# Two mixtures of experts: a table of tokens built by one-hot products instead of a scatter of rows

**Profiler page.** The page is one execution under the profiler, slowest core; times in us unless marked ns, Lnnn a source line. Parts: engine busy times, 40 slices in busy tenths (PEclk is TensorE's granted clock), DMA queues, the critical chain, the costliest instruction groups (busy, mean ns, idle before and its releaser), DMA issues. The chain is left out here.

```text
span 2674.9 us, 39115 instructions
## 1 busy us (share of the span) xinstructions
PE 1720.8 (64%) x10679; PEld 1195.5 (45%) x10679; DVE 1012.7 (38%) x2657; ACT 682.5 (26%) x1604; POOL 737.4 (28%) x982
## 2 busy tenths in 40 slices
PE   6999635469955399925827702886000898995794
PEld 2444312236624399922506302885000345663783
DVE  2555466445434222266774401332222104553100
ACT  4455303423320044302200100332000542222041
POOL 1000000014303322271003774223775003320324
PEclk9999767688755599956955756998555996565587
DMA  2600032000020177610000114997111000000073
GB/s 100 196 1 1 9 134 74 5 0 0 0 47 20 52 215 227 195 41 11 1 0 25 44 46 138 337 347 233 44 44 43 16 0 1 0 0 0 22 261 100
DMA packets 211664, 202.58 MB, mean 76 GB/s; under 512 B 24745, under 2 KB 183852, under 8 KB 211231
## 3 DMA queue, kind: packets, MB, share of 16 engines
q1 hardware_dynamic: 152825, 123.72, 15.7%
q0 software_dynamic: 26368, 60.47, 7.0%
q10 hardware_dynamic: 32384, 17.37, 2.1%
HBM read 152.25 MB, written 50.10 MB: 76 GB/s over the span
## 5 line engine op out<-in xcount | busy, mean ns | idle before, releaser
L2177 POOL DMA_INDIRECT slots_in<-moe_xtok,moe_slot x168 | 176.0, 1047 | 220.8 <-DVEq L2253 168.9
L2504 POOL DMA_INDIRECT gather_got<-slots_out,moe_slot x168 | 182.1, 1084 | 84.8 <-issue 50.6
L2457 DVE COPY experts_xT<-experts_x_ps 128x512 f32<-128x512 f32 (+1 forms) x68 | 42.7, 629 | 344.8 <-PE experts_x_ps L2346 344.8
L2363 PE MATMUL experts_up_ps<-experts_xT,experts_w 128*128 128x128 f32 x1088 | 142.2, 286 | 33.1 <-DMA experts_w<-in_L_ffn_W 25.5
L592 POOL TENSOR_TENSOR att_km<-a_k,att_head_mask 128x360 f32<-128x360 f32 x128 | 98.8, 793 | 201.4 <-PE att_vT_ps L700 200.6
L2363 PEld LDWEIGHTS experts_up_ps<-experts_xT,experts_w 128*128 128x128 f32 x1088 | 131.5, 198 | 41.6 <-issue 18.0
L2517 PE MATMUL gather_back<-ident,gather_mix 120*128 120x120 f32 x24 | 6.4, 421 | 208.1 <-DVEq L2550 208.1
L226 ACT ACT_TABLE_LOAD x11 | 14.1, 1283 | 474.1 <-PEq L77 474.1
L2346 PE MATMUL experts_x_ps<-ident,experts_rows 128*128 128x128 f32 x240 | 39.1, 282 | 138.7 <-DMA experts_rows<-slots_in 138.7
L2301 POOL DMA_DIRECT2D experts_w<-in_L_ffn_W x120 | 65.0, 541 | 213.6 <-issue 213.6
L1585 PE MATMUL expert_y_ps<-expert_w,expert_hid 128*90 128x128 f32 x1024 | 123.5, 274 | 0.0
(11 more groups left out here) (465 smaller groups left out, 3795.1 us busy)
## 6 DMA issues: line engine op xcount, KB each, us to landing
expert_w<-in_L_ffn_w SPq DMA_DIRECT2D x128, 256.0 KB, 3.4
experts_w<-in_L_ffn_W SPq DMA_DIRECT2D x104, 192.0 KB, 4.8
experts_w<-in_L_ffn_W POOLq DMA_DIRECT2D x104, 192.0 KB, 5.2
slots_in<-zeros SPq DMA_DIRECT2D x1, 13312.0 KB, 49.7
experts_rows<-slots_in SPq DMA_DIRECT2D x52, 256.0 KB, 5.9
slots_out<-experts_y ACTq DMA_DIRECT2D x52, 256.0 KB, 4.9
sink_gates<-gate_rows SPq DMA_DIRECT2D x6, 1920.0 KB, 8.3
experts_w<-in_L_ffn_W POOLq DMA_DIRECT2D x16, 514.0 KB, 4.4
```

The costliest lines, as they stand in the source:

```text
L2177: pool.indirect_dma_start(out=slots_in, out_offset=bass.IndirectOffsetOnAxis(ap=s.slot[:, j, t:t + 1], axis=0), in_=s.xtok[:, j, :], in_of ...
L2363: mm = pe.matmul(out, w[r][:, b, f * P:(f + 1) * P], xT[p][:, b * P:(b + 1) * P], start=True, stop=True)
L2504: pool.indirect_dma_start(out=got[i % 2][:, q, t, :], out_offset=None, in_=slots_out, in_offset=bass.IndirectOffsetOnAxis(ap=s.slot[:, QT ...
```

**Timings so far.**

| | before |
|---|---|
| median of 3 runs | 2682.61 us (2672.71 to 2684.97) |
| profiled execution | 2676.36 us |
| span in the profile | 2674.9 us |
| TensorE (PE) busy | 1720.8 us, 64% |
| VectorE (DVE) busy | 1012.7 us, 38% |
| ScalarE (ACT) busy | 682.5 us, 26% |
| GpSimd (POOL) busy | 737.4 us, 28% |
| mean granted clock of TensorE | 0.734 |

**Computes.**

```python
def _L2_ffn_ref(hidden_states, Wr, sWg, sWu, sWd, Wg, Wu, Wd):   # E = 64, K = 6, NS = 2
    for e in range(NS):
        shared = shared + _swiglu_ffn(x, sWg[e], sWu[e], sWd[e])
    logits = x @ Wr
    probs = jax.nn.softmax(logits, axis=-1)
    top_w, top_i = jax.lax.top_k(probs, K)
    top_w = top_w / jnp.sum(top_w, axis=-1, keepdims=True)
    gate = jnp.zeros((N, E), dtype=x.dtype).at[jnp.arange(N)[:, None], top_i].set(top_w)
    for e in range(E):
        routed = routed + _swiglu_ffn(x, Wg[e], Wu[e], Wd[e]) * gate[:, e:e + 1]
    out = (shared + routed + x).reshape(B, S, d)

def _L3_ffn_ref(x, Wr, br, W1, b1, W2, b2):                      # E = 8, TOP_K = 1
    router_logits = xf @ Wr + br
    topk_logits, topk_idx = jax.lax.top_k(router_logits, TOP_K)
    topk_gates = jax.nn.softmax(topk_logits, axis=1)
    for e in range(E):
        h = jax.nn.relu(xf @ W1[e] + b1[e])
        oe = h @ W2[e] + b2[e]
        mask = (idx_k == e)[:, None]
        out = out + jnp.where(mask, gate_k * oe, 0.0)
```

**Change tried.**

`choose_experts` and `dispatch` become one part, `choose`. It writes the rows of all tokens to memory in their own order (`token_rows`). For every tile and choice, VectorE makes a one-hot of the place within a block (120 x 128), GpSimd one of the block (120 x 200, or 120 x 32), multiplied by the token's number plus one; the products of the two add up in one bank of PSUM to a table, place by block, of token numbers. The experts fetch each block's rows by a column of that table with an indirect DMA on GpSimd. SyncE loads the weights (ScalarE a quarter of them in the mixture of 64). The blocks are 200 and 32, the loops over chunks and groups are written out, and the buffer `slots_in` is smaller.

```diff
-        def _(pool):
-            for j in range(NTT):
-                if j % QT == 0:
-                    pool.wait_ge(slots_ready, j // QT + 2)
-                for t in range(TOP):
-                    pool.indirect_dma_start(out=slots_in, out_offset=bass.IndirectOffsetOnAxis(ap=s.slot[:, j, t:t + 1], axis=0),
-                                            in_=s.xtok[:, j, :], in_offset=None, bounds_check=s.blocks * P - 1,
-                                            oob_is_err=False).then_inc(stored, 16)
-            pool.wait_ge(stored, 16 * NTT * TOP)
...
         @block.gpsimd
         def _(pool):
...
-                for b in range(BY_POOL):
-                    weights(pool, n, b, r, w_in_pool[r])
...
+            for n in range(GROUPS):
+                if n >= RING:
+                    pool.wait_ge(x_turned, n - RING + 1)
+                for b in range(G):
+                    at = n * G + b
+                    pool.indirect_dma_start(out=rows[n % RING][:, b, :], out_offset=None, in_=token_rows,
+                                            in_offset=bass.IndirectOffsetOnAxis(ap=s.index[:, at:at + 1], axis=0)
+                                            ).then_inc(rows_in[n % RING], 16)
 
         @block.sync
         def _(sp):
...
-                sp.dma_start(rows[r][:], slots_in[ts(n, G * P), :].rearrange("(b p) d -> p b d", p=P)).then_inc(rows_in[r], 16)
...
+            for n in range(GROUPS):
+                if n >= RING:
+                    sp.wait_ge(y_done, n - RING + 1)
+                for b in range(BY_SP):
+                    weights(sp, n, b, w_in[n % RING])
...
+def choose(nc, k, name, Wr, br, s, src, token_rows, shared=None):
...
+        def _(pool):
...
+            for j in range(NTT):
+                if j % QT == 0:
+                    pool.wait_ge(blk_ready, j // QT + 1)
+                if j >= RB:
+                    pool.wait_ge(turned, j - RB + 1)
+                for t in range(TOP):
+                    one = pool.tensor_scalar(in_blk[j % RB][:, t, :], iota_b[:], blk[:, j, t:t + 1], tok[:, j:j + 1],
+                                             ALU.is_equal, ALU.mult)
+                one.then_inc(in_ready, 1)
...
+            def turn(i):
+                for j in range(QT * i, QT * (i + 1)):
+                    pe.wait_ge(pos_ready, j + 1)
+                    pe.wait_ge(in_ready, j + 1)
+                    for t in range(TOP):
+                        mm = pe.matmul(inv_ps[0:R, 0:NB], at_pos[j % RB][:, t, :], in_blk[j % RB][:, t, :],
+                                       start=(j == 0 and t == 0), stop=(j == NTT - 1 and t == TOP - 1))
+                    mm.then_inc(turned, 1)
...
+            places(0)
+            for i in range(NLC):
+                if i + 1 < NLC:
+                    places(i + 1)
+                for e in range(SH):
+                    up(i, e)
+                    if e > 0:
+                        down(i, e - 1)
+                turn(i)
+                if SH:
+                    down(i, SH - 1)
...
+        def _(dve):
...
+                for q, j in enumerate(js):
+                    if j >= RB:
+                        dve.wait_ge(turned, j - RB + 1)
+                    dve.tensor_tensor(at_pos[j % RB][:], iota_r[:].unsqueeze(1).to_broadcast([TT, TOP, R]),
+                                      pos[:, q, :].unsqueeze(2).to_broadcast([TT, TOP, R]), ALU.is_equal).then_inc(pos_ready, 1)
+                if TOP > 1:
+                    wide = lambda x: x.unsqueeze(2).to_broadcast([TT, QT, TOP, E])
+                    dve.wait_ge(ex_ready, i + 1)
+                    dve.tensor_tensor(mine[:], wide(kp[:]), top[:, :, 0:TOP].unsqueeze(3).to_broadcast([TT, QT, TOP, E]), ALU.is_equal)
+                    dve.drain()
+                    dve.tensor_tensor(mine[:], mine[:], wide(ex[:, at, :]), ALU.mult)
+                    dve.drain()
+                    dve.tensor_reduce(s.gate[:, at, :], mine[:], AX_X, ALU.add)
+                    dve.drain()
+                if SH:
+                    cols = slice(i * LC, (i + 1) * LC)
+                    dve.tensor_tensor(k.h[:, cols], k.h[:, cols], src[:, cols], ALU.add)
+                    for e in range(SH):
+                        dve.wait_ge(silu_done, SH * i + e + 1)
+                        if SH * i + e > 0:
+                            dve.wait_ge(y_done, SH * i + e)
+                        dve.tensor_tensor(hid[:], act_g[:], u_ps[:, 0:LC], ALU.mult).then_inc(hid_ready, 1)
+                    dve.wait_ge(y_done, SH * (i + 1))
+                    dve.tensor_tensor(k.h[:, cols], k.h[:, cols], y_ps[:, 0:LC], ALU.add).then_inc(y_read, 1)
...
+            dve.wait_ge(turned, NTT)
+            dve.tensor_scalar(s.index[:], inv_ps[0:R, 0:NB], -1.0, 0.0, ALU.add, ALU.max)
```

More of the change, by code:

```diff
@@ L1966 @@
 TOP3, GROUP3 = 1, 2
[L1969 to L1991, removed]
@@ L1994, in choose_experts @@
[L1994 to L2027, removed]
-        def _(pool):
[L2029 to L2054, removed]
-            for j in range(NTT):
[L2056 to L2114, removed]
-                if soft:
-                    dve.tensor_tensor(s.gate[:, ts(i, QT), :], best[:, :, 0:TOP],
-                                      total_r[:].unsqueeze(2).to_broadcast([TT, QT, TOP]), ALU.mult)
-                for q in range(QT):
-                    dve.tensor_tensor(oh[:, q, :, :], s.iota[:].unsqueeze(1).to_broadcast([TT, TOP, E]),
-                                      bestf[:, q, :].unsqueeze(2).to_broadcast([TT, TOP, E]), ALU.is_equal)
-                dve.drain()
-                dve.tensor_reduce(s.both[:, ts(i, QT), :], oh[:].rearrange("p q t e -> p q e t"), AX_X, ALU.add)
-                dve.drain()
-            dve.drain().then_inc(chosen, 1)
-            dve.wait_ge(counted, 2)
-            dve.tensor_copy(count[:], tot_ps[:, 0:E])
-            dve.drain()
-            dve.tensor_tensor(over[:], count[:].unsqueeze(2).to_broadcast([TT, E, MOST_BLOCKS]),
-                              fill[:].unsqueeze(1).to_broadcast([TT, E, MOST_BLOCKS]), ALU.is_gt)
-            dve.drain()
-            dve.tensor_reduce(taken[:], over[:], AX_X, ALU.add)
-            dve.drain().then_inc(taken_ready, 1)
-            dve.wait_ge(taken_turned, 2)
-            dve.tensor_copy(takenT[:], lt_ps[:, 0:TT]).then_inc(takenT_ready, 1)
-            dve.wait_ge(first_done, 2)
-            dve.tensor_tensor(end[:], taken[:], tot_ps[:, 0:E], ALU.add)
-            dve.tensor_scalar(s.first[:], tot_ps[:, 0:E], float(P), None, ALU.mult)
-            dve.drain()
-            for w in range(spans):
-                dve.tensor_scalar(passed_end[:, w, :], end[:], number[:, w:w + 1], None, ALU.is_le)
-            dve.drain()
-            dve.tensor_reduce(owner[:], passed_end[:], AX_X, ALU.add)
-            dve.drain()
-            dve.tensor_scalar(owner[:], owner[:], float(E - 1), None, ALU.min)
-            dve.drain().then_inc(owner_ready, 1)
-            dve.wait_ge(owner_turned, 2)
-            dve.tensor_copy(s.table[:], row_ps[0:1, 0:s.blocks])
@@ L2266, in block_experts @@
-def block_experts(nc, k, name, s, W, B2, slots_in, slots_out):
+def block_experts(nc, k, name, s, W, B2, group, act_weights, token_rows, slots_out):
     relu = B2 is not None
-    G, GROUPS = s.group, s.blocks // s.group
+    G, GROUPS = group, s.blocks // group
     HID = (W.shape[2] // P) // 2 if relu else 1
@@ L2285, in block_experts @@
         y_ps = [c.ps(f"y_ps{p}", [P, BANK]) for p in range(2)]
-        rows_in, w_in = ([c.sem(f"{n}{r}") for r in range(RING)] for n in ("rows_in", "w_in"))
-        stored = [c.sem(f"stored{p}") for p in range(2)]
+        rows_in = [c.pool_dma_sem(f"rows_in{r}") for r in range(RING)]
+        w_in, w_in_act = ([c.sem0(f"{n}{r}") for r in range(RING)] for n in ("w_in", "w_in_act"))
+        stored = [c.sem0(f"stored{p}") for p in range(2)]
         x_turned, xT_ready, up_done, silu_done, hid_ready, y_done, y_read, y_ready = (
-            c.sem(n) for n in ("x_turned", "xT_ready", "up_done", "silu_done", "hid_ready", "y_done", "y_read", "y_ready"))
@@ L2291, in block_experts, with weights @@
-        BY_POOL = G // 2
-        w_in_pool = [c.pool_dma_sem(f"w_in_pool{r}") for r in range(RING)]
+            c.sem0(n) for n in ("x_turned", "xT_ready", "up_done", "silu_done", "hid_ready", "y_done", "y_read", "y_ready"))
+        BY_SP = G - act_weights
         W_INC = 16 * (2 if relu else 1)
         block = c.block()
-        def first(n, before):
-            return isinstance(n, int) and n < before
-        def weights(eng, n, b, r, loaded):
-            e = eng.value_load(s.table[0:1, bass.ds(n * G + b, 1)], min_val=0, max_val=s.E - 1)
-            eng.dma_start(w[r][:, b, :], W[ts(e, 1), :, :].rearrange("o d f -> d (o f)")).then_inc(loaded, 16)
+        def weights(eng, n, b, loaded):
+            e = eng.value_load(s.table[0:1, n * G + b:n * G + b + 1], min_val=0, max_val=s.E - 1)
```

(202 more changed lines are left out.)

398 lines of the change are left out of this document (271 added, 127 removed).

**Predicted.** The prediction took the 64-expert mixture as bound by GpSimd's row scatters, then memory. Plus 15 us there (-48 - 3 + 65) and minus 30 in the 8-expert mixture made minus 15: 2665 us, range 2610 to 2710.

**After the run.** The kernel now needs 0.56% less time.

The kernel after takes 2665.7 us (median of 10, 2647.63 to 2677.78) against 2682.09 us (median of 10): 16.4 us less, a ratio of 0.9944 with a 95% interval of 0.9919 to 0.997. The profiled execution is the fastest of the ten, 2647.63 us with a span of 2646.0 us, so its span shows 28.9 us less than the span before. The first thing to settle is which of those 28.9 us belong to the change.

A forecast was written before the change was run, and what follows sets the result against it.

The forecast's parts named there:

- Routing before the table: 64-expert mixture, before the table: logits, selection and counting take 54 us instead of 102.
- A chunk of the table: 64-expert mixture: each of six chunks takes 28 to 38 us, about 195 us in all, eating the scatters' saving.
- The predicted chain: Table chunks: TensorE's products wait for VectorE's 14 us of keys, one-hots and gates, and the two hardly overlap.
- A product of 200 columns: Table of the 64-expert mixture: each one-hot product takes 0.4 to 0.8 us, 10 to 18 us a chunk.
- TensorE's clock as the strongest danger: Table products: TensorE stays at the lower clock, chunks take 40 us, the table 45 us more, time about 2710 us.
- 200 row gathers on GpSimd: Experts of the 64-expert mixture: gathers at 1.37 us each take 270 us against 205, plus 65.
- The gather of results, taken as unchanged: 64-expert mixture, after the experts: the prediction gave no term for any change in this gather.
- The mixture of 8, minus 30 us: 8-expert mixture: 24 scatters of 1.30 us go, 31 us, little comes back, experts stay bound by products: minus 30.
- -48 - 3 + 65 - 30 = -16 us: Both mixtures: routing -48, table for scatters -3, experts +65, mixture of 8 -30; the prediction rounded to minus 15.

**Why the prediction was nearly right in the time and not in its terms.**

The main cause of the small gain: the mixture of 8 experts gained 34.5 us, and that of 64 lost 22.4 us of it, because its experts became 86.4 us longer. With the mixture of 8 changed alone the kernel took 2647.38 us, 0.9873 of before, against 2665.7 us (0.9944) with both. And 38 of the 86.4 us are no cost of the row gathers as such: they come from the padding rows all reading one row. With these spread over the tokens, and nothing else changed, the kernel took 2628.0 us, 0.9805 of before.

The prediction named 2665 us (its own sum, 15 us off 2682.6, gives 2667.6); the median is 2665.7. That the time came out is luck: wrong terms cancelled.

- **Routing before the table, in the mixture of 64, put at 54 us instead of 102.** It is 30 us; the gain is 72 us and not 48. The term was mis-sized by 24 us.
- **A chunk of the table (480 tokens) at 28 to 38 us, about 195 us in all, set by VectorE's work and TensorE's products one after the other.** A chunk is 38.0 us, at the end of that range, and the part takes 228 us to the experts' start, but the step failed: GpSimd sets it, which the prediction left out altogether. Its 24 one-hots of 200 columns take 1.254 us each on average, 30 us a chunk, and 8 us of keys and of TensorE's last products come between. With them made by VectorE (0.376 us each) a chunk took 34.2 us and the kernel 2643.71 us, 0.9863 of before. The predicted chain is the next limit, at about 27 us without those one-hots, an estimate from the 34.2 us less VectorE's 7.4 us for them.
- **A product of 200 columns at 0.4 to 0.8 us, and TensorE's clock as the strongest danger.** The products took 0.5 us each, 72 us in all, and waited 40.6 us for GpSimd, so they were not what set the time. (At 0.8 us a chunk's 24 products are 19 us, not the 18 that the prediction gave.) The chunks did come close to the 40 us that the prediction named for a low clock, but through GpSimd's one-hots; the granted clock was 0.76 from 1400 to 1500 us and 0.73 in the next 100 us.
- **200 row gathers on GpSimd, 270 us of experts instead of 205.** The mechanism was right: GpSimd issues one gather after the other, and the rate falls from 341 to 249 GB/s. It takes 1.25 us a gather and not 1.37, a price read from gathers that carried a bounds check, which these do not. With the padding spread the experts take 262.3 us against 213.7, plus 48.6 where 65 were forecast. What the step missed is the other 38 us: 200 x 128 rows are gathered and 2880 x 6 = 17280 of them are tokens; the other 8320 were sent to token 0. A packet of the gathers' queue cost the DMA engines 0.141 us in most of the stage and 0.72 us near its end (1790 to 1860 us), and there weights came 10 and 17 us late; with the padding spread it cost 0.137 us there. The dear packets are about those of the last 33 gathers. That fits blocks that hold only padding: the used blocks are some 135 for the tokens and about half a block more for each of 64 experts, near 167 of 200, an estimate from the shapes. Padding that stands between tokens in the used blocks cost little: up to there a packet took 0.129 us with the padding spread, and 0.141 without.
- **The gather of results, taken as unchanged.** It is 14.3 us shorter. The indirect DMAs lost their bounds check in the same diff, and each fell from 1.075 to 0.973 us. With the check put back each took 1.054 us and the stage 12 us more. The line stood in the full diff and no term of the sum answered to it.
- **The mixture of 8, minus 30 us, because 24 scatters of 1.30 us go and little comes back.** It measured minus 34.5 (31 to 35 in the five traces that have the change in it), but this step failed too, and the size is luck. The scatters did not run back to back: GpSimd waited 3.2 to 3.8 us for VectorE before each further four of them, and from the first to the experts' first load 53.5 us passed. The table that took their place needs 39.7 us, so most of that came back, and this part gives only 13.8 us. The rest comes from parts that the term did not name: routing 50.8 us became 40.6, from the experts' first hidden layer to the first mix of results 92.4 became 84.3 (with 30 blocks in the place of 32, which alone would be some 6 us, an estimate by their share), and the mixes 27.7 became 25.5. The granted clock in the routing and scatter or table part was 0.50 both before and after, so it is no part of that gain. What made this routing 10 us shorter was not tested.

So the sum was -48 - 3 + 65 - 30 = -16 us; the terms measured -72 + 24 + 86 - 14 - 35, with 1 us less ahead of the routing about -12 us in the traces. The mixture of 64 was forecast at plus 15 and measured plus 22. The medians of ten executions each differ by 16.4 us. The span of the one profiled execution fell by 28.9 us, but 16.8 of them lie before the changed mixtures, in code that is the same: in the attention there the granted clock was 0.79 in that execution, and 0.71 to 0.73 in the other traces, between the two levels of 1.2 and 2.4 GHz.

What stays open: why reads of one row cost the engines more; it is only shown that the rows named make the difference.

**What to carry to other kernels.**

When a table of indices has unused places, let them name different rows: here a default of 0 made some 33 gathers on end read one row, and the price fell on the weights that share the DMA engines with them. Price the whole part that goes, with its waits, against the whole part that comes: 24 scatters of 1.3 us stood for a part of 53.5 us, and the table that replaced them for one of 39.7 us. When work moves, price every engine that receives some, also the one that was idle: the idle engine's rate for the new operation has to come from a row of that engine and that operation. And compare stages of two traces by their lengths from a common event, since a stretch of unchanged code can differ by more than the change.

**What the runs showed of the hardware that was not expected.**

- GpSimd took 1.254 us on average for a compare and multiply of 120 x 200 with two scalars per partition, VectorE 0.376 us: 3.3 times. Half of GpSimd's took 1.025 us or less (count, then shortest, median and longest in ns in the first fence), but the first two of most chunks 3.4 and 2.8 us, while VectorE worked on its own one-hots and gates; whether that is the cause was not tested. The Trainium skill, GPSIMD Engine Reference, section 4.1 Engine selection, sends elementwise work to VectorE, as this trace bears out, but says that with one input GpSimd is "roughly line-rate"; for this operation the measurement decides, 3.3 times VectorE's time, and 2.7 times by the 1.025 us. On GpSimd a conversion of the same 120 x 200 took only 0.35 us, so the figure is of the operation, not of the size alone (second fence):

```profile
L2373 POOL TENSOR_SCALAR route_in_blk<-route_iota_b,route_blk,route_tok x144: 1024/1025/3438, 1349.5 to 1568.2; 120x200 f32<-120x200 f32 x144
```

```profile
1320.91 0.35 POOL L2356 CAST route_iota_b<-route_iota_b_i 120x200 f32<-120x200 int32 x1
```

- Where some 33 gathers on end name one row over and over, a packet took 0.72 us of a DMA engine; with the rows spread it took 0.137 us. The core then moved 92 GB/s at a DMA share of 1.03, and 277 GB/s at 0.92.
- The bounds check of an indirect DMA cost GpSimd 0.08 us of 1.054 us.
- In unchanged code one execution came out 17 to 23 us ahead of the others, with a granted clock of 0.79 in the attention against 0.71 to 0.73.
